# Third row tile's convolution split over the tail, normalising moved ahead of convolution steps, eighth tile's additions moved to units 2 to 6

**Profile.** The page is one execution under the profiler, slowest core; times in us unless marked ns, Lnnn a source line. Parts: engine busy times, 40 slices in busy tenths (PEclk is TensorE's granted clock), DMA queues, the critical chain, the costliest instruction groups (busy, mean ns, idle before and its releaser), DMA issues.

```text
span 174.2 us, 2681 instructions; the slowest of 8 cores (170.0 to 174.2 us)
## 1 busy us (share of the span) xinstructions
PE 142.2 (82%) x982; PEld 98.0 (56%) x982; DVE 111.3 (64%) x189; ACT 76.8 (44%) x152; POOL 91.1 (52%) x79
## 2 busy tenths in 40 slices
PE   0897897797999989999999895799999995474930
PEld 0466886585765635655555463567776772342710
DVE  6876456625443489357558589268938899855930
ACT  3454313339463435753783979425345641201010
POOL 5271000042558384747747899509454999873030
PEclk9999999789999999999999999789999999655585
DMA  3666299800005100000000000000000010034012
GB/s 38 204 155 148 75 264 348 283 5 0 0 0 136 52 0 2 4 0 0 0 4 2 0 0 4 0 0 2 4 0 0 0 66 0 0 136 165 4 54 78
DMA packets 3571, 9.71 MB, mean 56 GB/s; under 512 B 480, under 2 KB 480, under 8 KB 3552
## 3 DMA queue, kind: packets, MB, share of 16 engines
q1 hardware_dynamic: 2272, 5.25, 10.3%
q0 software_dynamic: 1280, 4.23, 8.3%
HBM read 7.38 MB, written 2.10 MB: 54 GB/s over the span
## 4 chain that ended last, share of the span: by engine, by line
PE 50%; DVE 32%; issue 6%; ACT 3%; DMA 3%; POOL 2%; POOLq 0%; DVEq 0%; ACTq 0%
DVE neg_max_short L1572 9%; DVE bank L1591 8%; DVE weights_then_rows L1627 8%; PE pair L1299 8%; PE bank L1276 7%; PE pair L1237 6%; PE pair L1313 6%; PE bank L1215 4%; PE pair L1215 4%; PE pair L1265 3%; DMA xg<-x_rows,token_at 3%; PE bank L1322 2%; DVE weights_then_rows L1624 2%; DVE bank L1594 2%; PE bank L1286 2%
## 5 line engine op out<-in xcount | busy, mean ns | idle before, releaser
L1745 POOL TENSOR_TENSOR prob_sum_short<-prob_sum_short,prob_short 128x768 f32<-128x768 f32 (+1 forms) x24 | 35.4, 1475 | 35.2 <-ACT prob_short L1422 33.4
L1572 DVE TENSOR_REDUCE neg_max_short<-pair 128x2 f32<-128x576 f32 x40 | 29.8, 756 | 18.4 <-PE pair L1237 18.3
L1422 ACT ACTIVATE prob_short<-pair,tail 128x768 f32<-128x768 f32 (+1 forms) x40 | 28.6, 737 | 25.3 <-PE pair L1265 22.6
L1627 DVE SCALAR_TENSOR_TENSOR weights_then_rows<-xg,weights_then_rows 128x512 f32<-128x512 f32 x28 | 27.2, 996 | 0.5
L1265 PE MATMUL pair<-q_parts_short 64*128 64x384 f32 (+1 forms) x240 | 25.1, 317 | 1.4 <-ACT shift_short L1413 0.8
L1276 PE MATMUL bank<-prob_short,v_short 128*64 128x384 f32 (+1 forms) x160 | 24.6, 422 | 0.0
L1745 POOL TENSOR_TENSOR prob_sum_short<-prob_short 128x768 f32<-128x768 f32 (+1 forms) x8 | 11.9, 1491 | 22.8 <-ACT prob_short L1422 22.7
L1265 PEld LDWEIGHTS pair<-q_parts_short 64*128 64x128 f32 x240 | 18.6, 189 | 6.8 <-issue 5.3
L1237 PE MATMUL pair<-q_parts_short 64*128 64x288 f32 x80 | 15.1, 390 | 6.4 <-DVE neg_max_short L1572 4.8
L1237 PEld LDWEIGHTS pair<-q_parts_short 64*128 64x128 f32 x80 | 7.4, 187 | 18.3 <-DVE neg_max_short L1572 11.8
L1591 DVE RECIPROCAL bank<-bank 128x384 f32<-128x384 f32 (+1 forms) x8 | 15.7, 1961 | 3.0 <-PE bank L1286 2.9
(11 more groups left out here) (123 smaller groups left out, 240.7 us busy)
## 6 DMA issues: line engine op xcount, KB each, us to landing
x_by_channel<-x SPq DMA_DIRECT2D x2, 1024.0 KB, 10.1
weights_then_rows<-wqT SPq DMA_DIRECT2D x1, 1024.0 KB
weights_then_rows<-woT SPq DMA_DIRECT2D x1, 1024.0 KB, 13.7
wo_by_row<-wo SPq DMA_DIRECT2D x1, 1024.0 KB, 15.9
xg<-x_rows,token_at POOLq DMA_INDIRECT x8, 5.1
out<-weights_then_rows,token_at POOLq DMA_INDIRECT x8
mask<-maskT SPq DMA_DIRECT2D x1, 4.0 KB, 1.9
```

The costliest lines, as they stand in the source:

```text
L1422: taken(nc.scalar.activation(r.prob[:, step % PROBS, :, 0:nq], s[:, :, 0:nq], ACT.Exp, bias=m.tail[:, i:i + 1], scale=SCALE), ("S", u, i))
L1572: taken(nc.vector.tensor_reduce(r.neg_max[:, u % 2, a, :, i - tiles_of(u)[0]], s[:, :, 0:HALF], AX.X, ALU.max, negate=True), ("M", u, i, a))
L1627: ins = nc.vector.scalar_tensor_tensor(y, m.xg[:, j, tap:tap + D], m.xg[:, j, PAD + D + tap:PAD + D + tap + 1], y, ALU.mult, ALU.add)
L1745: nc.gpsimd.tensor_tensor(total, first, r.prob[:, step % PROBS, :, 0:nq], ALU.add).then_inc(m.summed, 1)
```

**Starting point.**

| what | before |
|---|---|
| time, median of 3 | 175.92 us |
| profiled execution: its time, its span (slowest core) | 176.29 us, 174.2 us |
| spans of the 8 cores | 170.0 to 174.2 us |
| granted TensorE clock, mean of the slowest core | 0.918 |
| busy: TensorE, VectorE, ScalarE, GpSimd | 142.2, 111.3, 76.8, 91.1 us |

**Computes.**

```python
q = xt @ Wq.T                                   # xt: tokens x channels
scores = scale * einsum('bhqd,bhkd->bhqk', qh, qh)
logits = (scores * cmask + (1.0 - cmask) * NEG) * rmask
out = softmax(logits) @ qh  ->  @ Wo.T          # masked queries get the mean over all tokens
x = x + out
y = conv_general_dilated(x, w, (1,), [(K - 1, 0)], feature_group_count=C)   # w = cond[:, None, :], K = 8
x = x + y
```

**Modification.** Seven edits in the short path. The convolution of row tile 2 leaves unit 7 (bank 5) and is cut in two parts in the tail (bank 1): its high part between the third and fourth pair's products of W, its low part behind them, ahead of tile 4's convolution. In units 5 to 7 `normalise(u - 1)` goes ahead of that batch's convolution steps on VectorE. Tile 7's additions on GpSimd, and ScalarE's products for them, are spread over units 2 to 6, and its store moves from the end to unit 6. W(4) is listed ahead of W(3), each in the other's bank. The last unit's denominators take the fifth probability tile directly on TensorE, so GpSimd sums one tile fewer. The tap spreading for tiles 2 and 4 is a unit later, and the low parts of wo are made in reverse order.

```diff
--- before.py
+++ after.py
@@ -38,16 +38,17 @@
     2 * (((0, 0, 0), (0, 0, 0), (0, 0)),)
 KINDS = "T", "Q", "M", "V", "SH", "S", "O", "W", "C", "F", "MEAN", "MB", "DEN"
 TENSOR_TILES, POOL_TILES, LAST_TENSOR = (0, 2, 4), (7,), 4
-SPREAD_AT = PAIRS - 1, PAIRS, PAIRS + 1
+SPREAD_AT = PAIRS - 1, PAIRS + 1, PAIRS + 2
 TAP_ORDER = (PAD,) + tuple(range(PAD))
 CONV_STEPS = [(j, tap) for tap in TAP_ORDER for j in (5, 6)] + [(j, tap) for j in (1, 3) for tap in TAP_ORDER]
 CONV_BY = 5 * ((0, 0, 0),) + ((2, 5, 8), (11, 14, 17), (20, 22, 24))
-EXTRAS = [(j, None) for j in (5, 6, 0, 1, 2, 3, 4, 7)] + [(7, tap) for tap in range(PAD)]
-EXTRAS_BY = 0, 0, 0, 2, 5, 8, 12, 15
+EXTRAS = [(5, None), (6, None), (7, None), (0, None), (7, 0), (7, 1), (7, 2), (1, None), (7, 3), (7, 4), (2, None),
+          (7, 5), (7, 6), (3, None), (4, None)]
+EXTRAS_BY = 0, 0, 3, 6, 9, 12, 15, 15
 MADE = [(j, tap) for j, tap in EXTRAS if j < NT or tap is not None]
 PRODUCTS = 3
-MADE_BY = (0, 0, 0), (0, 0, 0), (0, 0, 0), (0, 0, 1), (2, 3, 3), (4, 5, 5), (6, 8, 9), (10, 11, 12)
-STORES = (), (), (), (), (), (), (0,), (5, 6), (1, 7, 2, 4, 3)
+MADE_BY = (0, 0, 0), (0, 0, 0), (0, 1, 1), (1, 2, 3), (4, 5, 6), (7, 8, 9), (10, 11, 12), (12, 12, 12)
+STORES = (), (), (), (), (), (), (7, 0), (5, 6), (1, 2, 4, 3)
 GROUPS = (0, 1), (1, 3), (3, 5), (5, TT)
 FOUND_BANKS = 3, 1, 3, 1
 WARM = 2, 2, 3, 2
@@ -1077,8 +1078,7 @@
                 (5, 2): [(("W", 1), 5), (("A", 0), None)],
                 (6, 0): [(("W", 2), 4)],
                 (6, 1): [(("C", 0), 5), (("A", 2), None)],
-                (7, 0): [(("C", 2), 5)],
-                (7, 1): [(("W", 3), 4), (("W", 4), 5)]}
+                (7, 1): [(("W", 4), 4), (("W", 3), 5)]}
         for u in range(UNITS - 1):
             side[u, 2] = [(("SH", u + 1), 2 * ((u * NT + NT) % 2))] + side.get((u, 2), [])
         self.opening = [key for key, _ in opening]
@@ -1107,6 +1107,7 @@
                 if b == 1 and u:
                     self._add(("DEN", u - 1), N_BANK)
         self._add(("DEN", UNITS - 1), N_BANK)
+        self._add(("C", 2), 1)
         self._add(("C", LAST_TENSOR), 0)
 
     def _add(self, key, bank):
@@ -1281,10 +1282,16 @@
     def denominators(u):
         nq = queries_of(u)[1] - queries_of(u)[0]
         s = claim(("DEN", u))
-        pe.wait_ge(m.summed, summed_to(u, NT - 1))
-        for hh in range(2):
-            last = nc.tensor.matmul(s[hh * DK:(hh + 1) * DK, 0:nq], m.ones[:, 0:DK],
-                                    r.prob_sum[:, u % 2, hh, 0:nq], start=True, stop=True)
+        terms = [r.prob_sum[:, u % 2]]
+        if u == UNITS - 1:
+            pe.wait_ge(m.summed, summed_to(u, NT - 2))
+            terms.append(r.prob[:, (u * NT + NT - 1) % PROBS])
+        else:
+            pe.wait_ge(m.summed, summed_to(u, NT - 1))
+        for n, term in enumerate(terms):
+            for hh in range(2):
+                last = nc.tensor.matmul(s[hh * DK:(hh + 1) * DK, 0:nq], m.ones[:, 0:DK], term[:, hh, 0:nq],
+                                        start=n == 0, stop=n == len(terms) - 1)
         made(last, ("DEN", u))
 
     def output_rows(j, pairs):
@@ -1301,18 +1308,27 @@
         if pairs[-1] == PAIRS - 1:
             made(last, ("W", j))
 
+    def convolve_part(j, part):
+
+        turn = TENSOR_TILES.index(j)
+        if part:
+            pe.wait_ge(m.rows_low, turn + 1)
+            rows = r.rows_lo[turn]
+        else:
+            claim(("C", j))
+            pe.wait_ge(m.taps_spread, (turn + 1) * TAPS)
+            pe.wait_ge(m.rows_high, turn + 1)
+            rows = r.rows_hi[turn]
+        y = m.banks[order.banks["C", j][0]]
+        for tap in range(TAPS):
+            last = nc.tensor.matmul(y, r.tap_diag[turn][:, tap, :], rows[:, tap:tap + D],
+                                    start=part == 0 and tap == 0, stop=part == 1 and tap == TAPS - 1)
+        if part:
+            made(last, ("C", j))
+
     def convolve(j):
-
-        y, turn = claim(("C", j)), TENSOR_TILES.index(j)
-        pe.wait_ge(m.taps_spread, (turn + 1) * TAPS)
-        pe.wait_ge(m.rows_high, turn + 1)
-        for part, rows in enumerate((r.rows_hi[turn], r.rows_lo[turn])):
-            if part:
-                pe.wait_ge(m.rows_low, turn + 1)
-            for tap in range(TAPS):
-                last = nc.tensor.matmul(y, r.tap_diag[turn][:, tap, :], rows[:, tap:tap + D],
-                                        start=part == 0 and tap == 0, stop=part == 1 and tap == TAPS - 1)
-        made(last, ("C", j))
+        convolve_part(j, 0)
+        convolve_part(j, 1)
 
     def mean_values():
 
@@ -1375,8 +1391,10 @@
     denominators(UNITS - 1)
     output_rows(4, [2])
     output_rows(3, [2])
+    convolve_part(2, 0)
     output_rows(4, [3])
     output_rows(3, [3])
+    convolve_part(2, 1)
     convolve(LAST_TENSOR)
 
 
@@ -1521,7 +1539,7 @@
             if u == 0 and b < 2:
                 channel_means(b)
             if u < DC and b == 2:
-                high_of_wo(u)
+                high_of_wo(DC - 1 - u)
             products_to(MADE_BY[u][b])
             for turn, at in enumerate(SPREAD_AT):
                 if u == at:
@@ -1530,6 +1548,7 @@
     raw_context(UNITS - 1)
     high_of_context(UNITS - 1)
     high_of_attended(LAST_TENSOR)
+    copy_convolved(2)
     copy_convolved(LAST_TENSOR)
 
 
@@ -1676,9 +1695,9 @@
                 choose(nc, dve, m, len(GROUPS) - 1)
             if b == 2 and u > PAIRS:
                 low_of_context(u - 1)
-            conv_to(CONV_BY[u][b])
             if b == 1 and u:
                 normalise(u - 1)
+            conv_to(CONV_BY[u][b])
     normalise(UNITS - 1)
     low_of_context(UNITS - 1)
     add_attended(4)
@@ -1704,7 +1723,7 @@
         scatter(j)
 
     def low_of_wo_chunk(c):
-        pool.wait_ge(m.wo_high, c + 1)
+        pool.wait_ge(m.wo_high, DC - c)
         nc.gpsimd.tensor_tensor(m.wo_lo[:, c, :], m.wo_t[:, c, :], f32(m.wo_hi[:, c, :]),
                                 ALU.subtract).then_inc(m.wo_low, 1)
 
@@ -1732,7 +1751,7 @@
     for u in range(UNITS):
         nq = queries_of(u)[1] - queries_of(u)[0]
         total = r.prob_sum[:, u % 2, :, 0:nq]
-        for i in range(1, NT):
+        for i in range(1, NT if u < UNITS - 1 else NT - 1):
             step = u * NT + i
             pool.wait_ge(m.taken["S"], step + 1)
             if i == 1:
@@ -1747,7 +1766,7 @@
             pool.wait_ge(m.taken["F"], 1)
             gather(nc, pool, m, len(GROUPS) - 1)
         if u < DC:
-            low_of_wo_chunk(u)
+            low_of_wo_chunk(DC - 1 - u)
         for n in range(done, EXTRAS_BY[u]):
             extra(n)
         done = EXTRAS_BY[u]
```

**Forecast.** From about 131 us a chain through VectorE was taken to bound the kernel. The last store starting near 163.8 instead of 169.13 us gains 5.3 us, less about 1 us for units 2 to 5: 171.6 us, range 169.3 to 175.0.

**Outcome.** Change in run time: -2.4%.

The changed kernel takes 171.55 us, the median of 4 runs (171.20 to 172.01), against 175.83 us before in the same comparison: a ratio of 0.9756, with a 95% interval of 0.972 to 0.979. The profiled execution took 172.01 us, its span on the slowest core is 169.9 us.

A forecast was written before the change was run, and what follows sets the result against it.

The forecast's parts named there:

- VectorE's last normalising about 2 us earlier: End of unit 7: without GpSimd's additions and with ScalarE's wait filled, the last normalising comes about 2 us earlier.
- Filling ScalarE's wait after the normalising of unit 6 with steps: VectorE, after unit 6's normalising: convolution steps fill the wait for ScalarE, counted within the about 2 us.
- W(4), listed first, releases its addition alone: Tail, after the last normalising: W(4) is released three of six products earlier, done near 155.2 instead of 158.2 us.
- The last store out of tile 4's queue: End of the tail: the last store need not queue behind tile 4's, starting near 163.8 instead of 169.13 us.
- About 1 us lost in units 2 to 5: Units 2 to 5: ScalarE's products wait for GpSimd sooner and VectorE's maxima run beside more additions, about 1 us lost.
- What decides is the clock ... Filled gaps should bring it back: TensorE in the tail: filled gaps bring the full clock back some 4 us into the tail, during tile 2's first half.
- holds up W(4) little: Tail: with the clock back, the first half of tile 2's convolution in front of W(4) delays it little.
- TensorE's queue at half clock: Tail: clock stays half, the queue of some 20 us runs to about 168.8, time 177.7 us; chance of slower 0.11.

**Why the time was predicted right, and one step of it was not.**

The forecast was 171.6 us, in a range of 169.3 to 175.0; measured were 171.55 us. The close hit owes something to luck.

The main cause of the gain is two of the parts: GpSimd's additions taken out of the last units (with the tap spreading and the order of the low parts of wo that go with them, not tried apart), and W(4), the output rows of tile 4, listed ahead of W(3). Put alone on the kernel before they gave 173.69 and 173.44 us (ratios 0.9854 and 0.9859), together 170.24 us (0.9683), which is more than the whole change (0.9756). The split of tile 2's convolution over the tail gave a part back: with it put back into unit 7, and all else as changed, the kernel took 169.90 us (0.9655).

Point by point:

- VectorE's last normalising about 2 us earlier, because GpSimd's additions no longer run beside its steps: right. With the new schedule of additions alone, in VectorE's old order, it came 2.0 us earlier (mean over the cores). The first step of tile 1 fell from 1.51 to 0.47 us there, two later steps from 2.42 to 1.53 us. The Trainium skill, "SBUF — State Buffer", section "Who interferes with whom", says that a VectorE instruction with two SBUF inputs contends with a GpSimd instruction that reads SBUF, and names tensor_scalar among the others that can, under conditions on its operands; this trace agrees for both.
- Filling ScalarE's wait after the normalising of unit 6 with steps was counted in the same 2 us: wrong for that share. With the normalising put back behind the steps the last normalising came 0.2 us later, and the kernel took 170.66 us, not more than the changed kernel's 171.55.
- W(4), listed first, releases its addition alone: right. With the listing put back the changed kernel took 172.89 us, 1.3 us more.
- The last store out of tile 4's queue: right, and the listing alone does it (0.3 us behind VectorE's last step, as against 1.3 us before).
- About 1 us lost in units 2 to 5: right in sign, too large. Tile 0's row copy in unit 5 comes 0.4 us later in the changed kernel, 0.6 us with the new schedule alone (mean over the cores, from the first context product).
- "What decides is the clock ... Filled gaps should bring it back": this step failed, and with it the claim that the first half of tile 2's convolution "holds up W(4) little", which holds only where the clock stays full. On the slowest core the clock was full again at 153.5 us, 3.5 us into the tail (the forecast had some 4), but before the first product of the filling, which began at 153.86; the convolution then held up W(4), and the addition waited 2.50 us. On four cores the clock never fell in the tail, where TensorE had waited 1.8 us ahead of the last denominators instead of 4.4, and there the addition waited 1.2 us. Without the filling it waited 1.06 us on every core, the last normalising came 0.5 us sooner, and the kernel was 1.65 us faster. The filling alone on the kernel before gave 175.02 us against 175.89.
- Not foreseen: the work that fills the tail is missing in unit 7. There the clock fell on seven of eight cores of the changed kernel, for 3.4 or 6.8 us, and on none when the convolution was put back.

So the sum came out because two misses of about half a microsecond set each other off. From the last normalising to W(4) the sum allowed 2.0 us (from 153.2 to 155.2), and the slowest core took 2.50; for units 2 to 5 it took off 1 us, and about 0.4 us were lost. VectorE's share, the listing and the store gave what was counted. With the 1 us that was taken off at the end the sum had VectorE's last step at 164.5 and the last store at 164.8 us; measured on the slowest core were 164.8 and 165.1 us.

The rival, TensorE's queue at half clock to 168.8 us and 177.7 us in all, did not occur. Two things stay open. One is why the clock falls on some cores and not on others after nearly equal waits: with tile 2's convolution back in unit 7 all eight cores waited 2.17 to 2.24 us, and it fell on three. The other is whether putting the normalising ahead costs 0.9 us or nothing, since the two kernels' runs nearly touch (170.61 to 171.31 and 171.20 to 172.01 us).

**What to carry to other kernels.**

Work that an off-path engine does beside the critical engine is not free: move it to where the critical engine waits, and see first what the step costs alone (0.47 us here) and beside it (1.51 us). Look at what a counting semaphore really releases: two entries in the other order were worth 2.5 us on the kernel before (ratio 0.9859) and 1.3 us on the changed one, for one line. Work put into a gap on one engine must be done before the wait ends: on the slowest core 1.9 us of convolution ended 1.6 us after the awaited rows were there (154.13 and 155.73 us) and held up the product that everything waited for. Ask, too, what the work leaves behind where it is taken away: here a gap in unit 7 that cost the clock there. And a change of several parts should be timed in parts: here two of them gave more than all together.

**What the runs showed of the hardware.**

TensorE's granted clock fell to half (1.2 of 2.4 GHz) around the end of waits of 2.18 us, 2.35 us and 2.71 us on slowest cores, while waits of 0.85 us, in the kernel with the normalising put back, left it full on all eight cores. Within the changed kernel waits of 1.80 to 1.81 us left it full on four cores, and waits of 2.35 us and more brought it down on the other four; with tile 2's convolution back in unit 7, waits of 2.17 to 2.24 us brought it down on three cores and not on five. The length of the last wait is not all: in unit 7 of the changed kernel it fell on the slowest core at 139.8 us, in a wait of 1.27 us that came behind waits of 0.61 and 0.93 us. In the tail of the changed kernel's slowest core it was full again at 153.5 us, with TensorE working without a break from 149.99. Kept busy through a wait of 4.4 us, TensorE kept its clock, got ahead, and lost it in the next wait (2.71 us), at no gain in time. And a single-input VectorE step over 128x512 took 1.51 us beside GpSimd's additions and 0.47 us without, a factor of 3.2, where the two-input steps took 1.21 and 0.77 us, a factor of 1.6.
